# A decoder layer on eight cores: an earlier first constant product and one more, biases copied in by ScalarE, last norms on VectorE, and new orders

## The edit

The first constant product no longer reads a tile that VectorE fills, but a constant of the program, and waits for nothing; 10 instead of 11 stand ahead of the first transposes and one stands between the first pattern and the first query product. The constant products at the start of the last block go from 5 and 1 to 6 and 4. The biases of the down projection come by an own DMA (a 128 x 512 tile, issued last) and are copied into PSUM by ScalarE (four copies of 128 x 256) instead of being products. The last norm is one VectorE instruction per sequence instead of two of ScalarE and one of VectorE. The orders of all four engines are changed in places; the ones around the start and the last block are shown.

```diff
@@ -34,14 +34,14 @@
-GROUPS = 4
+GROUPS = 2
@@ -180,8 +181,9 @@
             load(wup[:, :, :], wup_in, wup_ld)
+            load(bd[:, :], bd_in, bd_ld)
             for b in range(NB):
-                sp.wait_ge(out_ok[b], 2)
+                sp.wait_ge(out_ok[b], 1)
                 sp.dma_start(out[b], o_out[b][:, :]).then_inc(out_st, 16)
@@ -218,10 +220,10 @@
             rstd(0, mv_x, rs_x, OF_X)
+            ones_beside(1)
+            rstd(1, mv_x, rs_x, OF_X)
             ones_beside(0)
-            ones_beside(1)
             select_earlier()
-            rstd(1, mv_x, rs_x, OF_X)
             norm_a(0)
@@ -353,6 +355,15 @@
                 ac.activation(share[b][:, :], lg[b][:, 0:NE], ACT.Tanh, bias=mid[b][:, :]).then_inc(tanh_ok[b], 1)
+
+            def inner_bias(b, half):
+                if half == 0:
+                    act.wait_ge(z_ok[b], 1)
+                else:
+                    act.wait_ge(e_ok[1][b], 2)
+                act.wait_ge(bd_ld, 16)
+                dst = (GA[b], bank(2 * b))[half][:, 0:INNER // 2]
+                ac.activation(dst, bd[:, half * INNER // 2:(half + 1) * INNER // 2], ACT.Copy).then_inc(seed_ok[b][half], 1)

@@ -376,33 +387,24 @@

-            def centre_c(b):
-                act.wait_ge(mv_ok[b], MEAN_C)
-                ac.activation(ycc[b][:, :], GA[b][:, 0:D], ACT.Identity, bias=nmu[b][:, :]).then_inc(out_ok[b], 1)
-
-            def norm_c(b):
-                act.wait_ge(rs_ok[b], OF_C)
-                act.wait_ge(out_ok[b], 1)
-                scaled(o_out[b], ycc[b][:, :], rs_c[b][:, :]).then_inc(out_ok[b], 1)
-
             ac.activation(warm[:, :], neg_half[:, :], ACT.Exp)
+            spread_groups()
             centre_x(0)
...
             norm_x(1)
-            spread_groups()
             keys_a(0)
             normed_a(1)
+            keys_a(1)
+            values_a(0)
             spread_heads()
-            keys_a(1)
             turned_maxima(0, 0)
-            values_a(0)
+            weights(0, 0, 0)
             weights(0, 0, 1)
-            weights(0, 0, 0)
             scale_weights()
+            values_b(0)
             keys_b(0)
-            values_b(0)
             values_a(1)
@@ -411,48 +413,48 @@
             turned_xr(0)
+            norm_a(0)
+            keys_b(1)
             values_b(1)
-            keys_b(1)
             residual_a(1)
+            turned_maxima(1, 0)
             centre_a(1)
             rms_a(1)
-            turned_maxima(1, 0)
             turned_xr(1)
             weights(1, 0, 0)
+            gate_b(0)
             weights(1, 0, 1)
...
             turned_maxima_half(1, 1, 1)
-            gate_b(0)
             weights(1, 1, 0)
-            norm_a(0)
+            inner_bias(0, 1)
             weights(1, 1, 1)
+            norm_a(1)
+            gate_b(1)
+            inner_bias(0, 0)
             centre_b(0)
-            gate_b(1)
             norm_b(0)
+            ac.activation(warm[:, :], neg_half[:, :], ACT.Gelu)
+            inner_bias(1, 0)
             turned_x2(0)
-            norm_a(1)
-            ac.activation(warm[:, :], neg_half[:, :], ACT.Gelu)
-            inner(0, 1)
             centre_b(1)
+            inner_shared(0)
             norm_b(1)
             router_tanh(0)
-            inner_shared(0)
             turned_x2(1)
             inner(0, 0)
+            inner_bias(1, 1)
             residual_c(0)
+            inner_shared(1)
             inner_turned(0, 0)
             router_tanh(1)
-            inner_shared(1)
             inner(1, 0)
             residual_c(1)
+            inner(0, 1)
             inner(1, 1)
             inner_turned(1, 0)
+            inner_turned(1, 1)
             inner_turned(0, 1)
-            inner_turned(1, 1)
-            centre_c(0)
-            norm_c(0)
-            centre_c(1)
-            norm_c(1)

@@ -564,9 +568,10 @@

-            def mean_c(b):
-                dve.drain()
-                v.tensor_scalar(nmu[b][:, :], mv_c[b][:, 0:1], -1.0, None, ALU.mult).then_inc(mv_ok[b], 1)
+            def norm_c(b):
+                dve.wait_ge(rs_ok[b], OF_C)
+                v.tensor_scalar(o_out[b][:, :], GA[b][:, 0:D], mv_c[b][:, 0:1], rs_c[b][:, :], ALU.subtract,
+                                ALU.mult).then_inc(out_ok[b], 1)

@@ -605,27 +610,27 @@
             statistics_x(0)
-            statistics_x(1)
+            split_rows()
             negate_g()
             normed_a(0)
-            split_rows()
+            statistics_x(1)
             queries_a(0, 0)
...
             maxima(0, 0, 0)
-            masks()
             queries_a(1, 0)
             queries_a(1, 1)
+            masks()
+            maxima(0, 1, 0)
             maxima(0, 1, 1)
-            maxima(0, 1, 0)
             attended(0, 0)
...
             queries_b(0, 1)
+            maxima(1, 0, 0)
             maxima(1, 0, 1)
-            maxima(1, 0, 0)
             statistics_a(1)
@@ -633,22 +638,24 @@
             add_b(0)
+            statistics_b(0)
             attended(1, 1)
             add_b(1)
+            statistics_b(1)
             logits(0)
...
             router_weights(0)
-            weighted(0, 1)
             weighted(0, 0)
...
             weighted(1, 1)
+            weighted(0, 1)
             statistics_c(0)
-            mean_c(0)
             statistics_c(1)
-            mean_c(1)
+            norm_c(0)
+            norm_c(1)

@@ -664,8 +671,8 @@
                 for _ in range(n):
-                    mm(dst.rearrange("p (n k) -> p n k", k=P), ones_bf[:, :],
-                       ones_bf[:, :].unsqueeze(1).to_broadcast([P, 4, P]), start=True, stop=True)
+                    mm(dst.rearrange("p (n k) -> p n k", k=P), nc.const_aps.tensor(1.0, (P, P), BF16),
+                       nc.const_aps.tensor(1.0, (P, 4, P), BF16), start=True, stop=True)

@@ -904,11 +911,7 @@
                         pe.wait_ge(wdn_ld, 16)
-                    if half == 0:
-                        pe.wait_ge(z_ok[b], 1)
-                    else:
-                        pe.wait_ge(e_ok[1][b], 2)
-                    bias_row(dst, 2 + half, slice(0, D))
+                    pe.wait_ge(seed_ok[b][half], 1)
                 last = mm(dst, t3[b][:, k, :], wdn[:, k, half * INNER // 2:(half + 1) * INNER // 2], start=False,
@@ -948,10 +951,10 @@

-            pe.wait_ge(warm_ok, 1)
-            keep_clock(bank(3), 11)
+            keep_clock(bank(3), 10)
             turn_x(0)
             first_mask()
+            keep_clock(GA[1], 1)
             query_a(0, 0)
@@ -964,47 +967,48 @@
             scores(0, 0)
+            query_a(1, 1)
+            subtract(0, 0)
             value_a(1, 1)
-            subtract(0, 0)
+            key_b(0, 1)
             key_b(0, 0)
-            query_a(1, 1)
-            key_b(0, 1)
+            mask_half(0, 1, 0)
+            maxima_half(0, 1, 0)
             mask_half(0, 1, 1)
+            attend(0, 0, 0)
             maxima_half(0, 1, 1)
-            mask_half(0, 1, 0)
-            attend(0, 0, 0)
-            maxima_half(0, 1, 0)
             attend(0, 0, 1)
             value_b(0)
-            turn_maxima(0, 1, 0)
+            turn_maxima(0, 1, 1)
             scores(0, 1)
...
             attend(0, 1, 0)
+            mask_half(1, 0, 0)
+            attend(0, 1, 1)
             key_b(1, 0)
-            attend(0, 1, 1)
-            mask_half(1, 0, 0)
-            mask_half(1, 0, 1)
             turn_xr(0)
...
             value_b(1)
+            maxima_half(1, 0, 0)
+            mask_half(1, 0, 1)
             maxima_half(1, 0, 1)
-            maxima_half(1, 0, 0)
             gate_b(0, 0)
             out_a(1)
-            turn_maxima(1, 0, 0)
+            gate_b(0, 1)
+            turn_maxima(1, 0, 1)
             scores(1, 0)
+            subtract(1, 0)
             turn_xr(1)
-            subtract(1, 0)
             query_b(1, 0)
...
             mask_half(1, 1, 0)
-            gate_b(0, 1)
+            attend(1, 0, 0)
             maxima_half(1, 1, 0)
+            gate_b(1, 0)
             mask_half(1, 1, 1)
-            attend(1, 0, 0)
             maxima_half(1, 1, 1)
@@ -1016,20 +1020,18 @@
             attend(1, 1, 1)
-            gate_b(1, 0)
             gate_b(1, 1)
-            keep_clock(bank(3), 5)
+            keep_clock(bank(3), 6)
             turn_x2(0)
             out_b(1)
+            keep_clock(bank(3), 4)
+            router(0)
+            down(0, 0, 0)
             down(0, 1, 0)
-            router(0)
+            down(0, 0, 1)
+            turn_x2(1)
             down(0, 1, 1)
-            down(0, 0, 0)
-            down(0, 0, 1)
-            keep_clock(bank(3), 1)
-            turn_x2(1)
             turn_tail(0)
-            turn_inner(0, 1)
             router(1)
@@ -1040,8 +1042,9 @@
             up(0, 0)
+            turn_inner(1, 1)
             up_tail(1)
-            turn_inner(1, 1)
+            turn_inner(0, 1)
             up(1, 0)
```

(31 more changed lines are left out.)

## The computation

```python
x = layernorm(x + self_attention(x))          # 16 x 128 x 256, 16 heads of 16, causal, own inner layernorm
x = layernorm(x + gate * cross_attention(x))  # rmsnorm, key mask, sigmoid gate
logits = x @ gate_w.T                         # 8 experts, the two best are taken
h = gelu(x @ wd + bd) * combine               # 8 x 64 inner elements
out = h @ wu + combine @ bu + gelu(x @ ws_d.T + bs_d) @ ws_u.T + bs_u
x = layernorm(x + out)
```

## Baseline

| quantity | before |
|---|---|
| median, lowest, highest of 3 runs | 65.47, 65.3, 65.82 us |
| the profiled execution's time, and its span | 65.51 us, 63.5 us (core 2, the slowest) |
| PE, DVE, ACT, POOL busy | 55.7, 35.0, 33.9, 9.0 us (88%, 55%, 54%, 14%) |
| TensorE's part in the chain of waits | 73%, ACT 12%, DVE 7% |
| granted TensorE clock, eight cores | 0.983 to 1.0 |
| spans of the eight cores | 62.5 to 63.5 us |

### One profiled run, no edit

How to read it: one execution, slowest core, us unless ns; L and a number is a source line. 1 busy time by engine, 2 the same in 40 slices (tenths; PEclk the granted TensorE clock), 3 DMA queues, 4 the chain that set the end, 5 groups by cost and what they waited for, 6 DMA issues and landing times.

```text
span 63.4 us, 1563 instructions; the slowest of 8 cores (62.5 to 63.5 us)
## 1 busy us (share of the span) xinstructions
PE 55.7 (88%) x594; PEld 37.1 (59%) x594; DVE 35.0 (55%) x120; ACT 33.9 (54%) x73; POOL 9.0 (14%) x26
## 2 busy tenths in 40 slices
PE   3999999999999999999679999989999799999100
PEld 1234787766756766775347467757478288887000
DVE  4570946963379822867911499648737555403500
ACT  0752975331980988206078602993697747720740
POOL 5849100000000006000060000003002000000600
PEclk9999999999999999999999999999999999999985
DMA  0988988999710000000000000000000000000022
GB/s 0 184 98 298 342 227 261 277 339 324 275 36 10 0 0 0 0 0 10 0 0 5 0 0 10 0 0 0 0 0 0 0 0 0 0 0 0 0 83 83
DMA packets 2334, 4.54 MB, mean 72 GB/s; under 512 B 396, under 2 KB 1176, under 8 KB 2328
## 3 DMA queue, kind: packets, MB, share of 16 engines
q1 hardware_dynamic: 2304, 4.44, 24.6%
q10 hardware_dynamic: 24, 0.02, 0.1%
HBM read 4.19 MB, written 0.26 MB: 70 GB/s over the span
## 4 chain that ended last, share of the span: by engine, by line
PE 73%; ACT 12%; DVE 7%; issue 2%; POOL 1%; DVEq 1%; ACTq 0%
PE S L667 9%; PE G L659 8%; PE G L833 7%; PE G L946 4%; DVE nm L499 4%; PE G L870 4%; PE G L852 3%; PE G L684 3%; PE S L805 3%; ACT e L315 3%; PE S L755 3%; PE G L693 3%; PE G L705 3%; PE S L912 3%; PE G L876 3%
## 5 line engine op out<-in xcount | busy, mean ns | idle before, releaser
L499 DVE TENSOR_REDUCE nm<-S 128x8 bf16<-128x1024 f32 x8 | 9.5, 1221 | 2.8 <-PE S L755 2.8
L667 PE MATMUL S<-ones_bf 128*128 128x512 bf16 x17 | 6.5, 541 | 1.1 <-DVE ones_bf L584 1.1
L315 ACT ACTIVATE e<-S 128x1024 f32<-128x1024 f32 x4 | 3.9, 1021 | 2.2 <-PE S L816 2.2
L194 POOL TENSOR_TENSOR rs_r<-mv_r,neg_half 128x1 f32<-128x1 f32 x2 | 1.1, 548 | 24.3 <-DVE mv_a L518 24.3
L667 PEld LDWEIGHTS S<-ones_bf 128*128 128x128 bf16 x17 | 2.0, 126 | 4.1 <-issue 2.5
L315 ACT ACTIVATE e<-S,key_bias 128x1024 f32<-128x1024 f32 x4 | 4.3, 1111 | 0.0
L946 PE MATMUL G<-wup,h_t 128*128 128x256 f32 x16 | 3.8, 379 | 0.0
L504 DVE STREAM_TRANSPOSE ut<-G 128x512 f32<-128x512 f32 x4 | 2.8, 700 | 1.1 <-PE G L833 1.1
L484 DVE SCALAR_TENSOR_TENSOR q_a<-G,first_in,parity 128x256 f32<-128x256 f32 x4 | 1.9, 480 | 2.6 <-PE G L684 2.6
L194 POOL TENSOR_TENSOR rs_b<-mv_b,neg_half 128x1 f32<-128x1 f32 x2 | 1.1, 547 | 15.2 <-DVE mv_b L464 15.2
L522 DVE TENSOR_TENSOR q_b<-G,parity 128x256 f32<-128x256 f32 x4 | 1.6, 412 | 2.8 <-PE G L870 2.8
(11 more groups left out here) (167 smaller groups left out, 126.0 us busy)
## 6 DMA issues: line engine op xcount, KB each, us to landing
wb<-in_wb SPq DMA_DIRECT2D x2, 512.0 KB, 8.0
wup<-in_wup SPq DMA_DIRECT2D x1, 640.0 KB, 11.9
wdn<-in_wdn SPq DMA_DIRECT2D x1, 584.0 KB, 10.8
wq<-in_wq SPq DMA_DIRECT2D x2, 128.0 KB, 3.7
wk<-in_wk SPq DMA_DIRECT2D x1, 256.0 KB, 4.3
wv<-in_wv SPq DMA_DIRECT2D x1, 256.0 KB, 4.4
c_t<-in_ctx SPq DMA_DIRECT2D x1, 256.0 KB, 5.3
wo_a<-in_wo_a SPq DMA_DIRECT2D x1, 256.0 KB, 7.1
```

The lines of the kernel that those rows point to most:

```text
L194: gp.tensor_tensor(rs[b][:, :], mv[b][:, 1:2], neg_half[:, :], ALU.pow).then_inc(rs_ok[b], 1)
L315: ac.activation(e[b][:, 2 * j:2 * j + 2, :, :, :].rearrange("p r c a q -> p (r c a q)"), S[:, 2 * j:2 * j + 2, :, :, :].rearrange("p r c a ...
L499: v.tensor_reduce(nm[b][:, 2 * j:2 * j + 2, 0:HP], S[:, 2 * j:2 * j + 2, :, :, :].rearrange("p r c a k -> p r (c a) k"), op=ALU.max, axis= ...
L667: mm(dst.rearrange("p (n k) -> p n k", k=P), ones_bf[:, :], ones_bf[:, :].unsqueeze(1).to_broadcast([P, 4, P]), start=True, stop=True)
```

## Measured

Run time went down by 0.82%.

The kernel after takes 64.82 us (median of 15 runs, 64.45 to 65.46), the one before 65.42 us (65.2 to 65.82) in as many. The ratio is 0.9918, with a 95% interval of 0.9896 to 0.9941: 0.54 us (0.39 to 0.68) faster. That is the forecast side and inside the forecast range, but less than the 0.87 us that was forecast: the change is within 1%, which had a chance of 0.31, and not over 1%, which had 0.60. The ratio and the 0.54 us leave out executions in a slower state, the medians (0.60 us apart) do not.

The account below looks back on a forecast made before the run. The prediction took TensorE to bound the kernel from the start to about 28 us and again in the last block. Start, last block and end summed to 65.47 - 0.2 - 0.25 - 0.4 = 64.6 us, range 63.9 to 65.4 us.

Parts of the forecast that it names:

- the forecast side: Whole kernel: faster, at 64.6 us; chances 0.60 for faster by over 1%, 0.31 within 1%, 0.09 slower by over 1%.
- The last norm gains 0.4 us: End: one VectorE instruction of about 0.43 us ends the last scaling at 60.7 instead of 61.04 us, 0.4 us gained.
- The earlier constant products and the input's readiness gain 0.5 us at the transposes: Start: ten constant products end near 5.0 us, the input is ready at about 5.2 us; transposes gain 0.5 us.
- The added constant product gives 0.2 to 0.4 us of it back: Start: the constant product added ahead of the first query costs 0.2 to 0.4 us.
- A net 0.2 us from the start is carried to the end: Start: 0.2 us counted as gained in all, which the saturated TensorE carries on.
- The last block gains 0.25 us, as bias products leave TensorE: Last block: four bias products leave TensorE, one down product moves into a wait; 0.25 us gained.
- The router of the first sequence starts about 1 us later: Last block: 1.28 us table load ahead of the transposed copy delays this router about 1 us; four added constant products fill the wait.
- The rival: Last block: first sequence's delayed down products crowd the second's, costing over 1 us, 65.9 us; slower by over 1% had 0.09.

## Review

### Why the time fell by 0.54 us, and less than was forecast

The main cause of the outcome is a sum of two stretches that gained the same on every core of the profiled executions: the last norm, 3.02 to 2.77 us (0.25 us), and the attention blocks with their new orders, 18.68 to 18.48 us from the second to the fourth pair of row maxima on VectorE (0.19 us). The large rework of the last block and the earlier start, where half of the forecast gain was to come from, brought nothing that can be told from zero on the slowest core: 0.44 of the 0.54 us are these two stretches, and the 0.10 us left are inside the interval of 0.39 to 0.68 us. What a stretch gained is read from the traces; of the parts, run one by one, none but the last block alone changed the time clear of noise.

- *The last norm gains 0.4 us.* The mechanism was right, the size was not. The kernel before with this part alone shows 0.25 us in the trace, and its time gave a ratio of 0.9973 (0.9937 to 1.0009). The term was mis-sized twice: one VectorE instruction was taken as 0.43 us, the time of the statistics on the same tile, and it takes 0.54 us; and 61.04 less the 60.7 us of the forecast is 0.34, which was put down as 0.4.
- *The earlier constant products and the input's readiness gain 0.5 us at the transposes.* This was right for the slow cores. Transposes that began at 5.73 us on the slowest core before begin between 4.88 and 5.24 us on the eight cores after. The spread ahead of the centring took 0.40 us and not 0.61, as it now has half the groups, and did not delay the centring as counted; with four groups it took 0.61 us and did, by about 0.25 us. The input was ready at 4.81 to 5.18 us, where the forecast had 5.2.
- *The added constant product gives 0.2 to 0.4 us of it back.* This step failed. The product lies in TensorE's wait for ScalarE's scaled copy: the queries begin 0.98 us behind the transposes with and without it. Without it the kernel after takes 64.75 us (0.9888, 0.9833 to 0.9944, of the kernel before), no clear difference.
- *A net 0.2 us from the start is carried to the end.* On the slowest core, the one that is measured, this was not seen. With the start alone the kernel took 65.43 us against 65.38 (0.9958 to 1.0023, which leaves room for 0.2 us). The forecast left out VectorE's split of the rows: it now stands ahead of the scale that the first queries need, and waited 1.60 us for a 7.7 KB transfer on the slowest core. Putting the split back to its old place removed that wait on every core, and the time showed no clear change (64.74 us against 64.82). The trace offers the value weights as the next hold: they landed 6.4 us after their issue, at 9.45 us, on that same core, and TensorE waited for them on three of the eight cores, where in the profiled execution of before the value products began at 8.7 to 9.3 us on all cores and waited 0.24 us on one. So the median core's first maxima came 0.55 us earlier and the slowest core's 0.19 us later. One pair of executions does not settle that second figure: over four profiled executions with each start the median core's first maxima moved from 10.24 to 10.52 us down to 9.84 to 10.09 us, while the slowest core's lay at 10.45 to 11.07 us with the old start and at 10.24 to 11.12 us with the new one. Late transfers held slow cores with both starts. That they are what keeps the gain of the start from the slowest core was argued from the traces, not shown: no run changed the weights' transfers.
- *The last block gains 0.25 us, as bias products leave TensorE.* This step failed in its sum. Behind the second sequence's transposes the block did gain, 8.15 to 7.82 us, 0.33 us; how much of it is the bias products and how much the new orders there was not taken apart. But those transposes came 0.32 us later after the fourth maxima (13.43 to 13.75 us), as the gate and a bias copy stand ahead of the centring on ScalarE and TensorE comes 0.33 us later to the second sequence's output product. The two cancel: 21.57 us before and after from the fourth maxima to the last statistics. With the block alone the kernel was slower, 65.7 us (1.0027 to 1.0088), 22.02 us for that length. With the orders of the middle (the attention blocks) alone it was 21.73 us, and together 21.57: the middle moves two gate products ahead, ScalarE's gate comes 0.45 us sooner, and this takes back the 0.45 us that the block costs alone.
- *The router of the first sequence starts about 1 us later.* Right: 47.28 to 48.36 us on cores whose fourth maxima begin at the same 36.44 us. The table load was as counted, 1.28 us; the transposed copy ended at 48.27 instead of 46.14 us, with TensorE filled by constants for 0.86 us of it.
- *The rival, that copies and a late table load delay the first sequence, whose down products then crowd the second's behind the transposes, and cost over 1 us.* The delay is real, as just said, but the crowding did not come: behind the second sequence's transposes the stretch was 0.33 us shorter, with the block alone as well. The 0.45 us that the block costs alone arises ahead of those transposes.
- *What was left out:* the orders of the middle. Half of the key mask went behind the first half of the maxima products, which VectorE then meets 0.14 us sooner. The chain of waits of before showed these products in one block ahead; the forecast did not cost them.

The Trainium skill, "ScalarE: Activation LUTs", section "What ACT_TABLE_LOAD costs", gives about 1.28 us for the load and about 1.38 us more for a drain at every switch to a different set of tables. The load agrees (1.28 us, at 45.75 us); the drain does not show here: the load began 0.02 us behind the last scaling's end, and the next activation ran at its end, 47.04 us. The measurement decides: a switch cost ScalarE 1.28 us in this kernel.

### What to carry to other kernels

A rework and the orders around it are one change: here a block that costs 0.45 us alone costs nothing with two products moved ahead, so the parts measured alone can add up to the wrong sign: by the lengths in the traces -0.25 (last norm), 0 (start, which lies ahead of them), -0.03 (middle) and +0.45 us (last block) make +0.17 us, where the whole shows -0.44 us in the same lengths. Where a program runs on several cores and the slowest counts, an earlier start must be set against the latest arrival of the transfers behind it and not against the median core. When an instruction goes to another engine for its place in the order, take its length from a like instruction of that engine, and count what stands ahead of it.

### What the runs showed of the hardware

The granted clock in the profile's rows did not tell the early clock. It reads 1.00 in the whole start of both kernels (windows of TensorE, before, core 2: us, busy us and count, granted clock, share of DMA, GB/s):

```profile
0.00:2.00 2.00, 0.94 (x3) 1.00 0.10 17
2.00:4.00 2.00, 2.00 (x6) 1.00 0.80 165
4.00:5.70 1.70, 1.70 (x5) 1.00 0.96 186
```

Yet the constant products of 512 columns follow one another every 0.43 us there, which is 1.2 GHz, and every 0.22 us at 44.4 us (five in 1.08 us of the chain), 2.4 GHz. The trace has no clock record for this time: the first one stands at 6.87 us on this core, and the rows read 1.00 ahead of it too. Where the pace changes within the constants, the first record stands at that instant (4.11 us on core 0 before, 3.62 us on core 1 after). So the spacing of like products is the safer reading. The first record lies between 4.11 and 6.87 us on the eight cores before, where the constants begin at 1.06 us, and between 3.62 and 6.24 us after, where they begin at 0.78 us. Eleven products took between 4.04 and 4.88 us before, all of them at the slow pace on five of the eight cores (4.87 or 4.88 us); ten took between 3.72 and 4.43 us after, again all at the slow pace on five cores (4.27 to 4.43 us), while on the profiled core 1 the slow pace ended near 3.7 us. Before, this sorts the cores: where all eleven ran slowly the first maxima begin at 10.34 to 10.45 us, on the other three at 9.81 to 10.09 us. The Trainium skill, "TensorE: Matmul & The Clock Gate", section "Wait — 56ns, not 53.3ns?", gives 426.7 ns and 215.7 ns between products of 512 columns at the two clocks, and both paces of the trace agree.

In the profiled execution of the kernel after, the same transfer of 256 KB, issued at 3.05 to 3.07 us on every core, landed 4.4 to 6.4 us later, and a transfer of 7.7 KB issued at 1.39 us was there by 3.7 us on six cores and at 4.6 and 5.2 us on two.
